# Eight weight chunks instead of eleven before the attention loop, and an earlier gather of the second tile's keys and values

### What is the reference?

```python
xn = _layernorm(x)                                  # x: 16 x 2048 x 1024, f32
out = x + attn(xn) + ffn(xn)

# attn: 16 heads of 64; queries are permuted rows (mapping), and each block of 64
# queries sees 64 keys of one segment
qkv = xn @ Wqkv + bqkv
scores = einsum('bhnmd,bhnsd->bhnms', q[mrm] * 0.125, k[idx0]); mask where key_pos >= M
sexp = exp(scores - max(scores))
attn = (sexp @ v[idx0] / (1e-6 + sum(sexp))) @ Wproj + bproj

# ffn: every operand of a product is rounded to FP4 in blocks of 16 and scaled back
fp4(x): scale = max|block| / 6; round block / scale to {0, .5, 1, 1.5, 2, 3, 4, 6}; times scale
ffn = fp4(silu(fp4(xn) @ fp4(w_gate).T) * (fp4(xn) @ fp4(w_up).T)) @ fp4(w_down).T
```

### Which lines change?

The prologue holds eight chunks and each slot two, until all 60 are placed (slots 0 to 25). ScalarE's and VectorE's orders lose chunks 8, 9 and 10 in the prologue, and VectorE's statistics of the two normalised tiles that stood behind chunks 8 and 9 stand behind chunk 7. GpSimd issues the gathers of the second tile's keys and values right behind those of the first, and the projection weights' loads behind them, and not in slot 0. SyncE loads the first two feed-forward input tiles after all chunks and not between the last of them.

```diff
-NPRO = 11
-CHUNK_END = [min(NCH, NPRO + ((j + 1) * (NCH - NPRO) + 27) // (NTT - 4)) for j in range(NTT)]
+NPRO = 8
+CHUNK_END = [min(NCH, NPRO + 2 * (j + 1)) for j in range(NTT)]
...
-                    if c in (NCH - 1, NCH + 1):
-                        t = (c - (NCH - 1)) // 2
-
-                        sync.wait_ge(ln_ap.h, len(NORM))
-                        xld[t].inc(sync.dma_start(out=xb[t][:], in_=xin[128 * t:128 * (t + 1), :]), 16)
+
+                sync.wait_ge(ln_ap.h, len(NORM))
+                for t in range(2):
+                    xld[t].inc(sync.dma_start(out=xb[t][:], in_=xin[128 * t:128 * (t + 1), :]), 16)
...
                 gather_k(0)
+                gather_k(1)
                 gather_x(("k", 6))
                 gather_x(("k", 7))
-                for c in range(4):
-                    ld_wp.inc(pool.dma_start(out=Wp_sb[:, c, :], in_=Wproj[128 * c:128 * (c + 1), :]), 16)
                 norm_scale(("k", 5))
                 for i in range(4):
                     pool.wait_ge(v_st[i].h, v_stored(0))
                 gather_v(0)
-                for c in range(4, NKC):
+                gather_v(1)
+                for c in range(4):
                     ld_wp.inc(pool.dma_start(out=Wp_sb[:, c, :], in_=Wproj[128 * c:128 * (c + 1), :]), 16)
                 gather_x(("q", 6))
                 norm_scale(("q", 5))
+                for c in range(4, NKC):
+                    ld_wp.inc(pool.dma_start(out=Wp_sb[:, c, :], in_=Wproj[128 * c:128 * (c + 1), :]), 16)
                 for j in range(NTT):
-                    if j + 1 < NTT:
+                    if 1 <= j < NTT - 1:
                         if j + 1 == NT:
...
                         pool.wait_ge(s_max.h, j + 1)
                         gather_k(j + 1)
-                        if j >= 1:
-                            pool.wait_ge(pv_pe.h, j)
+                        pool.wait_ge(pv_pe.h, j)
                         gather_v(j + 1)
...
                 value_out(0, 2, 1)
-                quant(7)
                 value_out(0, 3, 0)
                 value_out(0, 3, 1)
-                quant(8)
-                quant(9)
...
-                behind = {0: [0, 1, 2, 3], 1: [4, 5], 4: [6, 7], 5: [8], 6: [9], 8: [10], 9: [11]}
+                behind = {0: [0, 1, 2, 3], 1: [4, 5], 4: [6, 7], 5: [8], 6: [9], 7: [10, 11]}
```

### Where does the old version spend its time?

How to read it: one execution, slowest core, us unless ns; L and a number is a source line. 1 busy time by engine, 2 the same in 40 slices (tenths; PEclk the granted TensorE clock), 3 DMA queues, 4 the chain that set the end, 5 groups by cost and what they waited for, 6 DMA issues and landing times.

```text
span 1513.3 us, 29411 instructions; the slowest of 8 cores (1503.3 to 1513.3 us)
## 1 busy us (share of the span) xinstructions
PE 1325.0 (88%) x9561; PEld 748.8 (49%) x9681; DVE 1167.8 (77%) x1689; ACT 924.7 (61%) x1354; POOL 397.4 (26%) x473
## 2 busy tenths in 40 slices
PE   1752888887787789899999999999999999999996
PEld 0322555555455555455555555555455555555552
DVE  4547667988988966999999999997567777777753
ACT  2535667777777755566566666665555556555553
POOL 6324434554545330121221221212111111111100
PEclk9976999999999999999999999999999999999998
DMA  9968556999988938867767768768546666665745
GB/s 202 214 167 210 164 163 199 235 226 207 221 210 202 213 110 199 141 121 150 131 139 149 142 130 163 118 132 141 115 83 117 115 112 117 116 115 103 119 70 79
DMA packets 257998, 229.29 MB, mean 152 GB/s; under 512 B 204724, under 2 KB 210484, under 8 KB 257592
## 3 DMA queue, kind: packets, MB, share of 16 engines
q1 hardware_dynamic: 221792, 115.91, 35.6%
q0 software_dynamic: 28128, 90.33, 31.8%
q10 hardware_dynamic: 7928, 21.17, 4.1%
HBM read 128.22 MB, written 75.53 MB: 135 GB/s over the span
## 4 chain that ended last, share of the span: by engine, by line
PE 67%; issue 9%; DMA 8%; ACT 8%; DVE 5%; POOL 1%; ACTq 1%; SPq 0%; another core or an unknown queue 0%; DVEq 0%; POOLq 0%
PE acc L963 19%; PE psPV L943 19%; PE psS L935 13%; PE psT L935 6%; PE acc L802 3%; DMA xg<-xin,xidx 3%; PE acc L856 3%; DMA xgk<-xin,xidx 2%; ACT wki L974 2%; PE acc L788 1%; ACT po L1059 1%; PE acc L775 1%; ACT wc L978 1%; DMA Kb<-kd,kgi 1%; DVE wrow L1258 1%
## 5 line engine op out<-in xcount | busy, mean ns | idle before, releaser
L943 PE MATMUL psPV<-wuT,xqT 128*128 128x384 bf16 (+1 forms) x1632 | 303.7, 329 | 0.0
L963 PE MATMUL acc<-wdT,hqT 128*128 128x512 bf16 x1098 | 249.3, 381 | 6.3 <-DMA wdT<-wdq_dram 3.3
L943 PEld LDWEIGHTS psPV<-wuT,xqT 128*128 128x128 bf16 x1632 | 159.7, 98 | 110.6
L935 PE MATMUL psS<-wgT,xqT 128*128 128x384 bf16 (+1 forms) x1112 | 208.1, 330 | 2.7 <-ACT sg L1224 2.7
L963 PEld LDWEIGHTS acc<-wdT,hqT 128*128 128x128 bf16 x1152 | 112.9, 98 | 135.5 <-issue 6.8
L1228 ACT COPY su<-psPV 128x384 f32<-128x384 f32 (+1 forms) x224 | 111.2, 496 | 100.4 <-PE psPV L943 99.7
L802 PE MATMUL acc<-xnT,Wq_sb 128*128 128x256 bf16 x1024 | 129.4, 290 | 46.3 <-ACT po L1059 34.5
L1194 ACT ACTIVATE hki<-sg 128x1152 int16<-128x1152 f32 (+1 forms) x96 | 94.2, 982 | 103.6 <-DVE sg L1527 103.6
L935 PEld LDWEIGHTS psS<-wgT,xqT 128*128 128x128 bf16 x1112 | 108.7, 98 | 85.6 <-issue 3.1
L802 PEld LDWEIGHTS acc<-xnT,Wq_sb 128*128 128x128 bf16 x1024 | 104.4, 104 | 76.8 <-issue 59.3
L633 POOL TENSOR_SCALAR xr<-xst 128x1 f32<-128x1 f32 x32 | 7.3, 229 | 482.1 <-DVE xst L1342 481.3
(11 more groups left out here) (124 smaller groups left out, 2277.4 us busy)
## 6 DMA issues: line engine op xcount, KB each, us to landing
out<-pp POOLq DMA_DIRECT2D x52, 512.0 KB, 6.9
out<-po ACTq DMA_DIRECT2D x32, 512.0 KB
xb<-xin SPq DMA_DIRECT2D x32, 512.0 KB, 8.8
out<-xin POOLq DMA_DIRECT2D x32, 512.0 KB, 10.0
wrow<-wd SPq DMA_DIRECT2D x24, 384.0 KB
wrow<-wg SPq DMA_DIRECT2D x18, 512.0 KB
wrow<-wu SPq DMA_DIRECT2D x18, 512.0 KB
xq_dram<-xqT SPq DMA_DIRECT2D x20, 256.0 KB, 3.8
```

Of the source, the lines that this page charges most:

```text
L935: m = pe.matmul(psG[g % 3][:, 0:iw], xq[:, k, :], wgT[p][:, k, i0:i0 + iw], start=(k == 0), stop=(k == NKC - 1))
L943: m = pe.matmul(psV[g % 3][:, 0:iw], xq[:, k, :], wuT[p][:, k, i0:i0 + iw], start=(k == 0), stop=(k == NKC - 1))
L963: m = pe.matmul(psD[oc], hqT[u % 4][:, k, :], wrows, start=(u == G_START[n] and k == 0), stop=(u == G_LAST[n] and k == PB[p] - 1))
```

### How fast was the old version?

| | |
|---|---|
| time, median of 3 runs | 1513.68 us (1512.69 to 1514.1) |
| the profiled execution | 1514.86 us, span of its slowest core 1513.3 us |
| PE busy over the span | 1325.0 us (88%) |
| VectorE busy | 1167.8 us (77%) |
| ScalarE busy | 924.7 us (61%) |
| GpSimd busy | 397.4 us (26%) |
| chain that ended last | PE 67%, issue 9%, DMA 8%, ACT 8%, DVE 5%, POOL 1% |

### Faster or slower?

New time over old: 0.9957, so close to no change.

The changed kernel takes 1505.94 us against 1512.99 us (medians of 20 runs each): 0.9957 of before, with a 95% interval of 0.9946 to 0.9969. The medians are of all runs, the ratio of the fast ones alone: 3 of the 20 before and 2 of the 20 after ran in a slower state with a lower granted clock. The profiled execution of the changed kernel took 1505.03 us.

A forecast was written before the change was run, and what follows sets the result against it. Waits bound the head, VectorE the slots from 8 on, PE the unchanged feed-forward part. 1513.7 - 12 (head) + 4 (slots) = 1505.7 us; predicted 1506, 1497 to 1517 in 8 of 10 cases.

The forecast's parts named there:

- The 15 us at the head: Head: with eight chunks VectorE is free by about 110, so the second slot begins near 128, some 15 us earlier.
- The step behind it: Head: GpSimd asks for the second tile's keys only behind the first maximum and the projection's weights; they land at 142.7.
- The part given back: Head: 4 MB of projection weights stand ahead of the third tile's keys, so 12 of 15 us are kept.
- Two more chunks in slots 2 to 7 at almost no cost: Slots 2 to 7: VectorE does not set the pace, so two more chunks fit at almost no cost.
- The cost of 4 us from slot 8 on: From slot 8, VectorE-bound: 18 doubles at 14.1 us and 2 empty slots, 274.4 against 273.9 us; cost put at 4.
- The forecast's start of slot 8: Slots 8 to 27: start taken as 255.7 us, end 529.6, giving 13.7 us per slot.
- The way to a slower kernel: Two chunks per slot fill the DMA engines: double slots 15.2 us, stage 20 us longer, end near 1521; slower: 0.14.
- The sum: Whole kernel: 1513.7 - 12 + 4 = 1505.7 us, the feed-forward part keeping its length.

### Why was the prediction right?

**The main cause** is that three weight chunks no longer stand ahead of the first scores. With the chunks moved alone the kernel took 0.994 of before, with GpSimd's earlier gather alone 1.0009, with both 0.9957. Each slot begins with VectorE's maximum of its tile's scores. In the kernel before, the second tile's scores stood behind two waits that end within a few microseconds of each other: VectorE's first maximum at 123 us (mean of the cores) with some 17 us of slot 0 behind it, and the second tile's keys, which landed at 140 to 143. On five of the eight cores the keys came last, by 0.7 to 4.1 us, on three they did not. The chunks weigh on both: VectorE's maximum comes 14 us earlier without them, and with the chunks moved alone the keys, asked for at the same moment, landed 5.7 us after the request and not 11.5 (core 2). Holding VectorE back again with 13 extra maxima returned the second maximum to 142.3 us (before: 142.2), on three cores without any wait for the keys. An earlier gather takes only the second of the two waits away, and slot 0 behind the first stays. The head is not the whole gain: with the chunks moved alone the cores' mean span fell by 8.8 us, 5.4 of them up to the third maximum and 2.7 in slots 8 to 27.

**The 15 us at the head** (VectorE free by 110, second slot near 128): right. The second maximum came at 128.1 us on the mean of the cores and at 142.2 before. The step behind it was loose: it had GpSimd ask for the keys behind the first maximum. GpSimd did not wait for that; it had waited 8.5 us for the value stores and then issued the weights (core 2), and with the chunks moved alone it asked no earlier. Both parts of the change were needed for the 14 us: the chunks alone left the second maximum at 136.7 us, the gather alone at 137.6.

**The part given back** (3 of 15 us, as the weights stand ahead of the third tile's keys): right in kind, too small, and the wrong transfer. Slot 1 grew from 18.5 to 24.3 us, because the rows of query tile 7 stood behind the weights and were under way for 11.7 us. With half of the weights issued later slot 1 took 20.4 us and the kernel 0.9887 of before; of the further 6.9 us (mean of the cores) 3.9 lie in slot 1, and 2.9 in slots 28 to 30, which are not shown to come from the weights. In the changed kernel the head thus kept 8.2 us (the third maximum at 152.4 against 160.6) and not 12; the earlier gather won 8.6 us in slot 0 over the chunks alone (18.6 against 27.2) and lost 5.8 in slot 1, and the total shows no difference between the two kernels.

**Two more chunks in slots 2 to 7 at almost no cost**: right, 89.7 us against 89.6.

**The cost of 4 us from slot 8 on**: this step was wrong; the stage got 2.9 us shorter. It priced a slot with two chunks at 14.1 us against a mean of 13.7, which makes slots with one chunk cheaper, some 12.5 us. They weren't: in the kernel before, the slots 11, 15, 19 and 23 with one chunk took 13.7 to 13.8 us (median of the cores), like the double ones around them. (The forecast's start of slot 8, 255.7 us, is no row of that core's trace; the slot's scores start at 254.9, and the mean stays 13.7.) In slot 23 of core 4 VectorE was idle for 4.1 us, and PE waited 3.1 us for ScalarE, which began the slot with the previous slot's last chunk; behind that wait the queries' 32 matmuls took 5.2 us at a mean granted clock of 0.68, where the next slot's took 3.65 at 1.00. This is PE in those two slots on core 4, and in slot 23 on core 2, where the row names ScalarE's copy of the projection as the end of the wait (on core 4 it names none):

```profile
470.53 5.18 PE L802 MATMUL acc<-xnT,Wq_sb 128*128 128x256 bf16 x32 [3.07 <-issue]
...
484.22 3.65 PE L802 MATMUL acc<-xnT,Wq_sb 128*128 128x256 bf16 x32 [1.17 <-issue]
...
464.23 4.95 PE L802 MATMUL acc<-xnT,Wq_sb 128*128 128x256 bf16 x32 [3.67 <-ACT po L1059]
```

On the seven cores other than core 4 that wait was 3.7 us, and the queries took 5.0 to 6.6.

So the chunk that a single slot lacked bought nothing there, and the slots freed at the end gave the gain: slots 26 and 27, without a chunk of their own, took 11.1 and 11.3 us where they had taken 12.9 and 13.8. That is not a law of single slots: with the same chunks spread over 28 slots one of them took 13.8 us, another 11.3, and the stage 273.3 us, no different from two per slot. Where the chunks stand within these slots is worth nothing measurable.

**The way to a slower kernel**, that two chunks in every slot fill the DMA engines and make a double slot 15.2 us long, was not taken: their share was 0.89 in 440 to 500 us, and double slots stayed at 13.8 to 14.2 us.

**The sum** was right (1506 us forecast, 1505.94 measured) with two terms off in opposite directions: 3.8 us less won at the head (8.2 of 12), 6.9 us more won in the slots (2.9 gained where 4 were to be paid), and 1.6 us of small losses in the other stages that were not forecast. That it came so close is luck in part: two steps of several microseconds each were off and cancelled. The cores' mean in the profiled executions fell by 9.5 us, the medians by 7.05.

What stays open is how much of the keys' earlier landing is owed to the three chunks' own transfers. Copies of the same size put the second maximum at 155 us, which overshoots what they stood for. With VectorE held back and the chunks' transfers gone, the keys took 7.6 to 9.6 us on the five cores that waited for them, between the 4.9 to 6.6 us of the chunks moved alone and the 9.9 to 12.0 of the kernel before.

### What carries over to other kernels?

Where two waits end close together, taking away either one moves little and both together much; look for the second one before pricing the first, and prefer the change that weighs on both. Work put into a queue ahead of a stage is paid where the next small transfer stands behind it, so issue large loads that are needed late behind the small ones that are needed soon. A mean over heavy and light iterations need not hold for either: read a light one by itself, since it may still carry the heavy one's tail.

### What did the runs show of the hardware that was not expected?

A 256 KB gather on two requests of GpSimd took 5.7 us or 11.5 us from the second request to its landing, asked for at the same moment on the same core, with nothing else changed but the place of the weight chunks. Copies of 1.7 MB in all on SyncE's queue stretched ScalarE's value stores ahead of that gather from 9.9 to 17.5 us on the same core and moved the second tile's maximum by 18.5 us on the mean of the cores.

Behind waits of 3.1 us (slot 23 of the kernel before, core 4) and 3.2 us (slot 13 with the chunks spread over 28 slots, core 0), PE's next 32 matmuls ran at a mean granted clock of 0.68 and 0.67 and took 5.2 and 5.3 us; behind waits of 1.2 and 1.0 us in the slots 24 and 20 of the same two runs they ran at 1.00 and took 3.65 us.
